# A transformer block on eight cores: rows in two halves from the last cross outputs through the feed-forward, and products of zeros at the outset

## Chip, cores and metric

The kernel runs on all 8 cores of one Trainium2 chip. Each core computes 512 of the 4 x 1024 rows; two cores share a batch. The time is the device time of the slowest core in microseconds, the median over executions.

## The reference

A block of a diffusion transformer on `x` (4, 1024, 256), with a condition vector and a context of 64 tokens. There are 16 heads of 64, a feed-forward of 1024 and rotary positions.

```python
attn_in = adaln(x, cond, ln1, g1, b1)        # ln(x) * w * (1 + cond @ gw + gb) + shift
x = attn(attn_in, attn_in, sa_*) + x         # self attention, all 1024 keys
cross_in = adaln(x, cond, ln1, g1, b1)
x = attn(cross_in, ln(context), ca_*) + x    # 64 keys
ffn_in = adaln(x, cond, ln2, g2, b2)
h = gelu(ffn_in @ ff_w1 + ff_b1)
x = h @ ff_w2 + ff_b2 + x
```

## The kernel before, in words

It is one program with a hand-written order for each engine; counters of semaphores tie them together. Columns are held transposed, [features, rows], with 512 own rows as four tiles of 128 (`QT = 4`). fp32 operands of the large products are split in a high and a low part, and three products of the parts are added (`split_products`). Heads go in pairs, `HP = 8` of them.

*Outset.* SyncE issues the loads in order: `x`, the condition, the gate vectors, the gate weights of the first modulation, identity, query and key weights, the other core's rows, value weights, tables. TensorE waits for the constants (memsets of VectorE and POOL), multiplies the gate weights with the condition (`gates(0)`, L387), transposes the normalised own rows (`turn(0)`, L401) and then interleaves projections of the first head pairs (L438) with the values (L422). VectorE normalises, turns the gate products into scale and shift (L1012), and makes the high and low columns (L1003, L969); ScalarE applies scale and shift (`modulate`, L764).

*Middle.* For eight head pairs: scores, exponentials on ScalarE (L826), products with the values, maxima on VectorE, row sums on POOL. Then the self output (L529).

*Cross stage.* For each head pair: query projection (L650), scores against 64 keys (L661), softmax on VectorE, ScalarE and POOL, transposed probabilities (`turn_probs`, L669), ScalarE's copy of them, and `cross_output` (L693), which adds the pair's share to four accumulators, one per row tile, of which each is a PSUM bank `acc(1, j)`. In the last rounds TensorE does, in this order, the output of pair t-2 and the transposes of pair t-1, and there is a single bank for transposes.

*Tail.* After the last output TensorE runs 16 fillers (`keep_warm`, L538: products of a weight tile into a bank that nobody reads), then `turn(3)`, then 5 more fillers. VectorE adds the accumulators to the rows and takes statistics tile by tile (`new_rows(1)`), POOL takes the power -1/2 (`power(3)`), VectorE normalises all four tiles, TensorE transposes, ScalarE modulates, VectorE makes high and low columns. In the feed-forward TensorE runs `hidden(i)` (L731, six products of 512 columns) two tiles ahead of `outer(i)` (L741, twelve products of 256 columns). ScalarE takes GELU and a copy, VectorE the low part (`h_lo`) of each hidden tile. At the end VectorE adds four row tiles and SyncE stores them.

```python
keep_warm(KEEP_WARM[1])      # 16
turn(3)
keep_warm(KEEP_WARM[2])      # 5
```

## Time and profile before

| | |
|---|---|
| median of 3 executions | 361.76 us (361.28 to 361.77) |
| profiled execution | 361.92 us |
| its slowest core (2): span | 360.1 us |
| spans of the eight cores | 357.4 to 360.1 us |
| granted TensorE clock, means of the cores | 0.998 to 1.000 |
| busy: PE, DVE, POOL, ACT | 93%, 68%, 50%, 45% |
| chain that ended last: PE, POOL, DVE, issue | 56%, 15%, 14%, 7% |

PE is TensorE, PEld its weight loads, DVE VectorE, ACT ScalarE, POOL GpSimd, SP SyncE. A product of fp32 operands that are not split shows as two passes in the profile, so 4 such products are x8. PE's busy share holds the fillers too, so it says nothing of useful work. A span runs from a core's first instruction to its last; the profiled execution's time is 1.8 us more. In a timeline row the first number is the start on the core, the second the duration; where instructions of one kind run together the row gives their count (x8) and the time from the first start to the last end, and a bracket gives the idle time of the engine ahead of them and what ended it.

### The profile page before, as it was taken

Reading aid. Unit: us, or ns where it says so; the run is one execution under the profiler, and the core shown is the slowest. Engines: PE = TensorE matmul, PEld = TensorE weight load, DVE = VectorE, ACT = ScalarE, POOL = GpSimd, SP = SyncE. Lnnn points to the kernel's source line nnn. Section 1 sums busy time; section 2 is a strip of 40 time slices with the busy share of each in tenths; the row PEclk is TensorE's granted clock in tenths of the full one; section 3 lists DMA queues with packets and bytes.
Section 4 is the critical chain, followed back from the end, with each engine's and each line's share of the span. In section 5 each row is a group of like instructions: output and inputs, shape, how many; then the busy total and the mean of one; then the engine's idle time right before and its main releaser. Section 6 shows DMA issues by size and latency. Waiting matters only on the chain.

```text
span 360.1 us, 4501 instructions; the slowest of 8 cores (357.4 to 360.1 us)
## 1 busy us (share of the span) xinstructions
PE 334.0 (93%) x1647; PEld 183.9 (51%) x1647; DVE 245.6 (68%) x332; ACT 163.0 (45%) x218; POOL 179.9 (50%) x128
## 2 busy tenths in 40 slices
PE   0799998999999999999999998989999999989996
PEld 0677764533433434434434423323494568776796
DVE  2466568866776886886876877669754899735523
ACT  1344534544544554463564455566214426231741
POOL 1033134379478487496596696840105529931200
PEclk9999999999999999999999999999999999999999
DMA  6762011041042142202101105410280222000001
GB/s 153 256 215 90 29 58 31 30 175 31 29 176 60 66 141 61 88 2 75 73 2 59 60 1 113 152 30 1 47 216 34 87 89 88 0 2 0 0 2 58
DMA packets 17345, 25.91 MB, mean 72 GB/s; under 512 B 4638, under 2 KB 10910, under 8 KB 16940
## 3 DMA queue, kind: packets, MB, share of 16 engines
q1 hardware_dynamic: 17324, 25.64, 22.2%
q8 instruction: 13, 0.21, 0.2%
q14 instruction: 8, 0.07, 0.1%
HBM read 16.40 MB, written 0.58 MB: 47 GB/s over the span
## 4 chain that ended last, share of the span: by engine, by line
PE 56%; POOL 15%; DVE 14%; issue 7%; ACT 4%; DMA 3%; SPq 1%; DVEq 0%; POOLq 0%; ACTq 0%
PE banks L488 10%; PE banks L474 8%; PE banks L438 8%; POOL z_swap L1295 6%; POOL sums L1295 5%; PE banks L422 4%; DVE turned L969 4%; PE banks L453 4%; DVE maxima L1069 4%; PE banks L529 3%; PE banks L731 3%; PE banks L741 3%; PE banks L468 2%; DMA gate_weights<-in_gate_w 2%; PE banks L693 2%
## 5 line engine op out<-in xcount | busy, mean ns | idle before, releaser
L1295 POOL TENSOR_TENSOR sums<-sums,probs 128x512 f32<-128x512 f32 x70 | 99.0, 1436 | 13.6 <-ACT probs L826 10.6
L1069 DVE TENSOR_REDUCE maxima<-banks 128x2 f32<-128x1024 f32 x64 | 78.1, 1223 | 33.5 <-PE banks L453 33.1
L826 ACT ACTIVATE probs<-banks 128x1024 f32<-128x1024 f32 x64 | 62.9, 1022 | 73.8 <-PE banks L474 73.8
L1295 POOL TENSOR_TENSOR z_swap<-z_swap,sin 128x512 f32<-128x512 f32 x24 | 39.0, 1641 | 58.9 <-DMA z_swap<-z 58.9
L474 PE MATMUL banks<-turned 64*128 64x512 f32 x256 | 63.6, 615 | 0.0
L488 PE MATMUL banks<-probs,values 128*64 128x512 f32 x256 | 63.0, 604 | 0.0
L453 PE MATMUL banks<-k_hi,q_hi 64*128 64x512 f32 x128 | 37.4, 585 | 3.7 <-DVE maxima L1069 3.7
L474 PEld LDWEIGHTS banks<-turned 64*128 64x128 f32 x256 | 22.0, 186 | 22.8 <-issue 22.8
L488 PEld LDWEIGHTS banks<-probs,values 128*64 128x64 f32 x256 | 15.6, 136 | 29.6 <-issue 27.3
L453 PEld LDWEIGHTS banks<-k_hi,q_hi 64*128 64x128 f32 x128 | 11.9, 184 | 36.8 <-issue 22.6
L969 DVE TENSOR_TENSOR turned<-z_swap,z 128x512 f32<-128x512 f32 (+1 forms) x16 | 22.1, 1382 | 7.9 <-POOL z_swap L1295 7.9
L1295 POOL TENSOR_TENSOR ln_rstd<-ln_var_eps,minus_half 128x4 f32<-128x4 f32 x4 | 4.1, 1021 | 44.1 <-DVE ln_var_eps L985 44.1
L756 ACT ACTIVATE z<-banks 128x512 f32<-128x512 f32 x24 | 14.4, 598 | 21.0 <-PE banks L438 21.0
L438 PE MATMUL banks<-xt_hi,wqk_hi 128*128 128x512 f32 x48 | 22.1, 460 | 1.6 <-DVE xt_hi L1003 1.4
L438 PE MATMUL banks<-xt_hi,wqk_lo 128*128 128x512 f32 x48 | 19.4, 403 | 0.0
L468 PE MATMUL banks<-neg_max,row_of_ones 32*128 32x512 f32 x128 | 16.1, 493 | 1.9 <-ACT probs L826 1.1
L969 DVE TENSOR_TENSOR sums<-sums,probs 128x1024 f32<-128x1024 f32 x13 | 15.9, 1224 | 2.6 <-POOL sums L1295 2.0
L693 PE MATMUL banks<-values_times_wo,cross_probs_turned 128*128 128x256 f32 x64 | 15.7, 388 | 2.1 <-ACT cross_probs_turned L756 2.1
L756 ACT ACTIVATE values<-banks 128x512 f32<-128x512 f32 x16 | 9.6, 598 | 17.5 <-PE banks L422 17.5
L438 PEld LDWEIGHTS banks<-xt_hi,wqk_hi 128*128 128x128 f32 x48 | 9.2, 191 | 16.0 <-issue 8.9
L969 DVE TENSOR_TENSOR z<-z,cos 128x512 f32<-128x512 f32 (+1 forms) x16 | 16.6, 1037 | 0.3 <-DMA z_swap<-z 0.3
L438 PE MATMUL banks<-xt_lo,wqk_hi 128*128 128x512 f32 x48 | 15.5, 404 | 0.0
(143 smaller groups left out, 571.5 us busy)
## 6 DMA issues: line engine op xcount, KB each, us to landing
z_swap<-z SPq DMA_DIRECT2D x16, 256.0 KB, 2.3
wqk_raw<-in_w_qk SPq DMA_DIRECT2D x8, 256.0 KB, 2.6
z_swap<-z SPq DMA_DIRECT2D x16, 128.0 KB, 2.0
w_raw<-in_ff_w SPq DMA_DIRECT2D x2, 1024.0 KB, 9.5
cross_z_swap<-cross_z SPq DMA_DIRECT2D x16, 128.0 KB, 2.0
divisor<-inv_d SPq DMA_DIRECT2D x14, 128.0 KB, 3.0
gate_weights<-in_gate_w SPq DMA_DIRECT2D x4, 256.0 KB, 6.3
wv_raw<-in_w_v SPq DMA_DIRECT2D x2, 512.0 KB, 8.0
```

Source lines behind the costliest of these rows:

```text
L422: mm = nc.tensor.matmul(bank(n % 2), x[:, k, key_cols(kt)], w[:, k], start=(i == 0), stop=(i == len(steps) - 1))
L438: mm = nc.tensor.matmul(bank(WORK), w[:, k, min(seg, 1)], x[:, k, seg_cols[seg]], start=(i == 0), stop=(i == len(steps) - 1))
L453: mm = nc.tensor.matmul(bank(scan_banks(p, n) + h), m.q_hi[p % 2][HEADS[h], qt * P:(qt + 1) * P], m.k_hi[p % 2][HEADS[h], half * HALF:(hal ...
L468: nc.tensor.matmul(bank(2 * b + h), m.row_of_ones[rows], m.neg[rows], start=True, stop=False, tile_position=(rows.start, 0))
L474: mm = nc.tensor.matmul(bank(2 * b + h), rotated_rows[HEADS[h], 1 + kt // QT, (kt % QT) * P:(kt % QT + 1) * P], rotated_rows[HEADS[h], 0], ...
L488: mm = nc.tensor.matmul(bank(O_BANK)[HEADS[h]], m.v[:, kt, dims], m.probs[(p * KT + kt) % PROBS][:, h], start=(kt == 0), stop=(kt == KT - 1))
L693: mm = nc.tensor.matmul(acc(1, j), m.cp_t[p][:, j * P:(j + 1) * P], m.folded[:, p], start=(p == 0), stop=(p == HP - 1))
L756: copy = lambda dst, src: nc.scalar.activation(dst, src, ACT.Copy)
L826: nc.scalar.activation(m.probs[n % PROBS][:].rearrange("p h n -> p (h n)"), banks[:, 2 * (kt % 2):2 * (kt % 2) + 2].rearrange("p h n -> p ...
L969: tensor = lambda out_, a, b, op: nc.vector.tensor_tensor(out_, a, b, op)
L1069: nc.vector.tensor_reduce(m.maxima[:, :, qt, half:half + 1], banks[:, scan_banks(p, n):scan_banks(p, n) + 2], AX.X, ALU.max) \
L1295: tensor = lambda out_, a, b, op: nc.gpsimd.tensor_tensor(out_, a, b, op)
```

## The change

Two parts, one at each end of the program.

At the outset a tile of zeros is made by VectorE ahead of the other constants, and TensorE multiplies it with itself 27 times before the gate products and 4 times after the first transposes. `x` and the gate weights are laid out on the host so that each partition reads one run; four gate loads become two, and the condition is a ninth vector of `gate_vec`.

At the end the rows go in two halves (`half_tiles(0)`: tiles 0 and 1, `half_tiles(1)`: 2 and 3). From head pair `HELD_FROM = 2` on, `cross_output` in the loop does the first half only. The second half's share follows after the loop, the last pair's after the first half's transposes. Norm, modulation and feed-forward are done by halves of 256 columns: 32 steps in place of 8 + 8, with three banks for hidden tiles instead of four. The 21 fillers before the feed-forward become 3.

```diff
-KEEP_WARM = (3, 16, 5)
+HELD_FROM = 2
+HQ = HALF // 2
+WARM_START = (27, 4)
...
+        self.zeros = at("zeros", 39, [HALF], F32R)
...
+    ff_acc = lambda j: bank((1, 2, 3, 0)[j])[:, 0:D]
+    ff_banks = (6, 4, 7)
+    half_tiles = lambda a: range(2 * a, 2 * a + 2)
+    half_cols = lambda a: slice(a * HQ, (a + 1) * HQ)
+    half_turned = lambda a, k: bank(4 + a)[:, k * HQ:(k + 1) * HQ]
...
-            sp.dma_start(m.x[:], by_rows("x", 2 * QT)[:, 0:QT]).then_inc(s.x_in.sem, 16)
-            sp.dma_start(m.cond[:], io["cond"]).then_inc(s.gate_in.sem, 16)
+            sp.dma_start(m.x[:], io["x"][:, 0:QT]).then_inc(s.x_in.sem, 16)
+            sp.dma_start(m.gate_w[:, 0:2], io["gate_w"][:, 0:2]).then_inc(s.gate_in.sem, 16)
             sp.dma_start(m.vec[:], io["gate_vec"]).then_inc(s.gate_in.sem, 16)
-            for n in range(2):
-                sp.dma_start(m.gate_w[:, n], by_rows(f"gate_w{n}", KD)).then_inc(s.gate_in.sem, 16)
...
             pe.wait_ge(*s.const.at(0))
+            keep_warm(WARM_START[0], m.zeros[:])
             gates(0)
             pe.wait_ge(*s.ident_in.at(0))
             turn(0)
+            keep_warm(WARM_START[1], m.zeros[:])
...
-                    cross_output(t - 2, range(QT - 1 if t == 2 else QT))
+                    cross_output(t - 2, range(QT - 1 if t == 2 else QT if t - 2 < HELD_FROM else 2))
...
-            keep_warm(KEEP_WARM[1])
-            turn(3)
-            keep_warm(KEEP_WARM[2])
+            for p in range(HELD_FROM, HP - 1):
+                cross_output(p, half_tiles(1))
+            turn_half(0)
+            cross_output(HP - 1, half_tiles(1))
+            keep_warm(3)
...
-                    mm = nc.tensor.matmul(bank(4 + i % 4), w[:, k, i * P:(i + 1) * P], x[:, k, 0:HALF], start=(n == 0),
-                                          stop=(n == len(steps) - 1))
+                    mm = nc.tensor.matmul(bank(ff_banks[n % 3])[:, 0:HQ], w[:, k, i * P:(i + 1) * P], x[:, k, half_cols(a)],
+                                          start=(c == 0), stop=(c == len(steps) - 1))
...
-            for i in range(TILES + 2):
-                if i < TILES:
-                    hidden(i)
-                if i >= 2:
-                    outer(i - 2)
+            for n in range(2 * TILES + 2):
+                if n == 5:
+                    turn_half(1)
+                if n < 2 * TILES:
+                    hidden(n)
+                if n >= 2:
+                    outer(n - 2)
...
+            nc.vector.memset(as_f32(m.zeros[:]), 0.0).then_inc(s.const.sem, 1)
             nc.vector.memset(m.ones[:], 1.0).then_inc(s.const.sem, 1)
...
+            half_rows(0)
+            half_columns(0)
+            half_rows(1)
+            for n in range(2 * TILES):
+                low_hidden(n)
+                if n == 4:
+                    half_columns(1)
+                if n == TILES + 2:
+                    dve.wait_ge(*s.ff_bias.at(0))
+                    for j in half_tiles(0):
+                        out_row(j)
+            for j in half_tiles(1):
+                out_row(j)
...
-            power(3)
-            pool.wait_ge(*s.ln_low.at(3))
+            for a in range(2):
+                pool.wait_ge(*s.f_var.at(a))
+                tiles = slice(2 * a, 2 * a + 2)
+                tensor(m.rstd[:, tiles], m.var_eps[:, tiles], m.minus_half[:, tiles], ALU.pow).then_inc(s.f_rstd.sem, 1)
+            pool.wait_ge(*s.ln_xn.at(3))
+            pool.wait_ge(*s.f_low.at(1))
             tensor(m.x[:], m.x[:], rows(m.b2), ALU.add).then_inc(s.ff_bias.sem, 1)
```

`half_rows(a)` adds two accumulators to their rows, takes statistics, waits for POOL's power and normalises. `half_columns(a)` waits for ScalarE's `modulate_half(a)` and makes high and low columns. `low_hidden(n)` is the subtraction for a hidden half tile; `outer(n)` waits for it. `turn_half(a)` transposes two tiles.

Three places of the order. First TensorE at the end, before: from the last output in the loop to the feed-forward. `values_times_wo` marks `cross_output`, `cq_hi` alone a filler, `ident_sb,xn` the transposes of the normalised rows, `w_hi` and `w_lo` the weights of the feed-forward.

```order
L669 MATMUL banks<-ident_sb,cross_probs_158 128x128 x4
L693 MATMUL banks<-values_times_wo,cross_probs_turned_167 128x256 x4
L538 MATMUL banks<-cq_hi 128x512 x16
L401 MATMUL banks<-ident_sb,xn_132 128x128 x8
L538 MATMUL banks<-cq_hi 128x512 x5
L731 MATMUL banks<-xt_hi,w_hi 128x512
L731 MATMUL banks<-xt_hi,w_lo 128x512
```

The same place in the change:

```order
L677 MATMUL banks<-ident_sb,cross_probs_158 128x128 x4
L701 MATMUL banks<-values_times_wo,cross_probs_turned_167 128x256 x2
L701 MATMUL banks<-values_times_wo,cross_probs_turned_162 128x256 x2
L701 MATMUL banks<-values_times_wo,cross_probs_turned_163 128x256 x2
L701 MATMUL banks<-values_times_wo,cross_probs_turned_164 128x256 x2
L701 MATMUL banks<-values_times_wo,cross_probs_turned_165 128x256 x2
L701 MATMUL banks<-values_times_wo,cross_probs_turned_166 128x256 x2
L735 MATMUL banks<-ident_sb,xn_132 128x128 x4
L701 MATMUL banks<-values_times_wo,cross_probs_turned_167 128x256 x2
L544 MATMUL banks<-cq_hi 128x512 x3
L761 MATMUL banks<-xt_hi,w_hi 128x256
```

Ten products of the held half stand where the 16 fillers stood, and four transposes where eight did.

VectorE at the same place, in the change, from the first half's additions to the low parts of the hidden tiles:

```order
L1014 TENSOR_TENSOR x_rows<-banks,x_rows 128x256 x2
L1019 BN_STATS ln_stats<-x_rows 128x6 x2
L1331 BN_AGGR ln_moments<-ln_stats 128x2 x2
...
L1014 TENSOR_TENSOR xt_lo<-y_133,xt_hi 128x256
L1014 TENSOR_TENSOR x_rows<-banks,x_rows 128x256 x2
L1019 BN_STATS ln_stats<-x_rows 128x6 x2
L1331 BN_AGGR ln_moments<-ln_stats 128x2 x2
L1334 TENSOR_SCALAR ln_var_eps<-ln_moments 128x2
L1339 TENSOR_SCALAR xn_132<-x_rows,ln_moments,ln_rstd 128x256 x2
L1014 TENSOR_TENSOR h_lo<-hidden,h_hi 128x256 x5
```

The second half's additions and norm now stand between the first half's columns and the first `h_lo`; before, all four tiles' norm came ahead of all columns, and `h_lo` followed the columns directly.

TensorE at the outset, in the change; before, rows two, three and five alone stood there.

```order
L544 MATMUL banks<-zeros 128x512 x27
L393 MATMUL banks<-gate_vec_sb,gate_weights 128x1 x8
L405 MATMUL banks<-ident_sb,xn_87 128x128 x8
L544 MATMUL banks<-zeros 128x512 x4
L442 MATMUL banks<-xt_hi,wqk_hi 128x512
```

Products of zeros stand ahead of the gate products and ahead of the first projection.

## Rows read from the trace of the kernel before

**Rows 1.** Timeline, core 2 then core 0: start us, us, engine, line, operation, out<-in.

```profile
62.09 1.92 ACT L826 ACTIVATE probs<-banks 128x1024 f32<-128x1024 f32 x2
...
356.05 1.43 DVE L969 TENSOR_TENSOR out_sb<-banks,x_rows 128x256 f32<-128x256 f32 x4 [1.23 <-PE banks L741]
...
58.92 1.92 ACT L826 ACTIVATE probs<-banks 128x1024 f32<-128x1024 f32 x2
...
352.87 1.43 DVE L969 TENSOR_TENSOR out_sb<-banks,x_rows 128x256 f32<-128x256 f32 x4 [1.23 <-PE banks L741]
```

**Rows 2.** Timeline of core 2, the outset.

```profile
0.91 0.17 DVE L1122 MEMSET row_max<- 128x128 f32 x1
...
10.81 3.54 PE L387 MATMUL banks<-cond_sb,gate_weights 128*128 128x1 f32 x16 [10.81 <-DMA gate_weights<-in_gate_w]
...
15.42 1.57 ACT L764 ACTIVATE y<-banks,mod_c,mod_a 128x512 f32<-128x512 f32 x2 [2.99 <-PE banks L401]
...
16.80 0.77 PE L438 MATMUL banks<-xt_hi,wqk_hi 128*128 128x512 f32 x1 [0.63 <-DVE xt_hi L1003]
...
19.65 0.78 PE L422 MATMUL banks<-wv_hi,xt_hi 128*128 128x512 f32 x1
...
23.09 0.48 PE L438 MATMUL banks<-xt_hi,wqk_hi 128*128 128x512 f32 x1
```

**Rows 3.** Timeline of core 2, the second gate products.

```profile
33.83 1.84 PE L387 MATMUL banks<-cond_sb,gate_weights 128*128 128x1 f32 x16
```

**Rows 4.** Timeline of TensorE on core 0, then on core 7.

```profile
14.50 0.77 PE L438 MATMUL banks<-xt_hi,wqk_hi 128*128 128x512 f32 x1 [0.63 <-DVE xt_hi L1003]
...
17.93 0.42 PE L422 MATMUL banks<-wv_lo,xt_hi 128*128 128x512 f32 x1
...
15.50 0.77 PE L438 MATMUL banks<-xt_hi,wqk_hi 128*128 128x512 f32 x1 [0.63 <-DVE xt_hi L1003]
...
21.05 0.63 PE L422 MATMUL banks<-wv_hi,xt_hi 128*128 128x512 f32 x1
21.48 0.48 PE L422 MATMUL banks<-wv_lo,xt_hi 128*128 128x512 f32 x1
```

**Rows 5.** Windows of core 2: us, engines' busy us (instructions), granted clock, DMA share, GB/s.

```profile
6.00:9.00 3.00, 0.00 (x0) 0.00 (x0) 1.76 (x10) 0.00 (x0) 1.02 (x1) 1.00 0.91 178
...
12.00:15.00 3.00, 3.00 (x16) 3.00 (x16) 0.57 (x6) 0.43 (x1) 0.00 (x0) 1.00 0.96 341
```

**Rows 6.** Chain that ended last, tail: start us, us, engine, out, line, count.

```profile
327.13 3.65 PE banks L538 x16
...
341.43 1.43 PE banks L741 x12
342.87 1.39 PE banks L731 x6
```

**Rows 7.** Timeline of core 2, the tail.

```profile
318.35 1.04 POOL L1295 TENSOR_TENSOR cross_probs<-cross_probs,cross_sum 128x512 f32<-128x512 f32 x1 [2.54 <-DVE cross_sum L1274]
...
318.90 1.59 PEld L693 LDWEIGHTS banks<-values_times_wo,cross_probs_turned 128*128 128x128 f32 x8 [0.93 <-ACT cross_probs_turned L756]
...
325.13 1.99 PE L693 MATMUL banks<-values_times_wo,cross_probs_turned 128*128 128x256 f32 x8 [0.69 <-ACT cross_probs_turned L756]
...
325.94 0.79 DVE L969 TENSOR_TENSOR x_rows<-banks,x_rows 128x256 f32<-128x256 f32 x2 [5.62 <-PE banks L693]
...
329.26 1.02 POOL L1295 TENSOR_TENSOR ln_rstd<-ln_var_eps,minus_half 128x4 f32<-128x4 f32 x1 [7.82 <-DVE ln_var_eps L985]
...
330.31 1.38 DVE L993 TENSOR_SCALAR xn<-x_rows,ln_moments,ln_rstd 128x256 f32<-128x256 f32 x4 [1.14 <-POOL ln_rstd L1295]
...
332.18 1.45 ACT L764 ACTIVATE y<-banks,mod_c,mod_a 128x512 f32<-128x512 f32 x2 [7.10 <-PE banks L401]
...
333.63 0.47 PE L731 MATMUL banks<-xt_hi,w_hi 128*128 128x512 f32 x1
...
356.51 1.83 SPq L375 DMA_DIRECT2D out_rows<-out_sb  x4
```

157 lines of the change are left out of this document (105 added, 52 removed).

## The prediction

> **What bounds the kernel now.** I first took the middle out of the question. On core 2, the slowest, the first exponential of the self attention starts at 62.09 us and the last four row additions at 356.05; on core 0 the same two starts are at 58.92 and 352.87 [rows 1]. The distances are 293.96 and 293.95 us. So what a core loses before the first exponential it carries to the end unchanged, and the change leaves that middle alone up to the cross stage. The sum has two terms: the outset and the tail.
>
> Outset, in the order of time [rows 2]. TensorE does nothing until the gate weights land at 10.81. Its 16 passes of the gate products take 3.54 us; the same 16 take 1.84 us at 33.83 [rows 3]. The first projection starts at 16.80, the first product of the values at 19.65, the next projection at 23.09. The first products lie 0.43 us apart (21.05 and 21.48 on core 7, [rows 4]), fillers later on 3.65/16 = 0.23 [rows 6]. That is the lower of TensorE's two levels (1.2 GHz) against the upper (2.4), although the column of the granted clock reads 1.00 there too [rows 5]. After the first projection product the fast spacing comes 3.5 us later on core 0 (14.50 to the row at 17.93, whose 0.42 us is between the two) and 6.1 us later on core 7 (15.50 to 21.48, 0.48 us) [rows 4].
>
> Tail [rows 6, 7]. Four tiles of one cross output are 8 passes and load their weights for 1.59 us, so 0.2 each. The last such group starts at 325.13; VectorE begins to add at 325.94; statistics, POOL's power (329.26), normalising (330.31), the transposes and ScalarE's modulation (332.18) follow one another, and the first feed-forward product starts at 333.63. TensorE meanwhile has only fillers, 3.65 us of them in one go. From there it is the bound: 12 outer passes take 1.43 us, 6 hidden ones 1.39, and that eight times each.
>
> **The outset, worked out.** The zero products wait for the new memset. A 128-column memset took 0.17 us [rows 2]; 512 columns cost 0.5 to 0.7, so they start near 1.7. From then until the fast spacing I take 3.5 to 6.1 us, as in rows 4. At 0.43 us slow and 0.228 fast (3.65/16, rows 6), 27 of them end at 1.7 + 3.5 + 18.9 x 0.228 = 9.5, or at 1.7 + 6.1 + 12.8 x 0.228 = 10.7. The time is that of the slowest of eight cores, so I take 10.6 rather than the middle.
> The gate weights should land before that. The input of 512 KB and the gate weights are now 4 KB runs in a partition instead of rows of 1 KB, and the tiny condition transfer is gone. Between 6 and 9 us the 16 DMA engines are 0.91 busy and move 178 GB/s; from 12 to 15 us, with more of the long runs among the packets, they are 0.96 busy and move 341 [rows 5]. The bounds for the landing are therefore 10.8 (no gain at all) and about 7.5 (the higher rate from the first transfer on). I take 8.7, which the zero products hide.
> By the Trainium skill (DMA: Bandwidth & Descriptors, Specifications), a transfer of 512 B is already enough for line rate, so that rows of 1 KB would lose nothing and the weights would not come sooner. The trace speaks against it as the whole story, with 178 against 341 GB/s at nearly the same busy share; by it the sum would be 0.2 us higher.
> Then, against core 2: gate products at 10.6 instead of 10.81, 0.2; 16 passes at the fast spacing, 3.54 - 1.84 = 1.7; ScalarE's modulation starts at 15.42, 1.07 after the passes end, waiting for slow transposes, and with fast ones VectorE's chain of small operations ends that wait about 0.8 after, 0.25; from the first value product to the next projection 3.44 us against 12 x 0.228 = 2.74, 0.7. The piece between the first projection and the first value product (2.85 us) is VectorE's casts and subtractions and stays. The four zero products after the transposes need 0.9 us and lie in the 2 us in which TensorE waits for the modulation: nothing. The merged transfers free SyncE's queue earlier: nothing, since what follows lands before it is read. **Outset: 2.85 us.**
>
> **The tail, worked out.** In the draining rounds TensorE does output, transposes, and then waits for ScalarE's copy. Halving the outputs of heads 2 to 7 in the loop takes 4 passes, 0.8 us, out of each round. Earlier ones pay nothing: POOL paces them. Three late rounds would give 2.4, but POOL's scaling of head 6 (318.35 + 1.04) is then what the transposes wait for and eats about 0.35. So the last looped output starts near 325.13 - 2.05 = 323.1, and VectorE, as before 0.81 later, at 323.9.
> VectorE's part before POOL was 3.3 us for four tiles (325.94 to 329.26), some 1.95 for two; POOL's power with its handing on 1.05; two of four normalised tiles 0.65. The first half is ready at 327.6. TensorE is through the 4 + 20 passes by 323.1 + 4.8 = 327.9, so the held-back outputs cover the norm almost exactly. Transposes, the last held output and three fillers bring it to 330.0. The modulation begins near 328.75; before, 1.45 us lay between its start and the first product (332.18 to 333.63), with half the columns some 1.1. So the **feed-forward begins at about 330.0 instead of 333.63: 3.6 us sooner.**
> What is late next is VectorE. Its queue has the second half's additions, statistics and normalising between the first half's columns and the first `low_hidden`. It finishes the columns near 330.75, then needs 1.85 us, waits 1.05 for POOL, normalises 0.65 and subtracts 0.4: 334.75. TensorE has run hidden tiles 0, 1 and 2 by 332.4 and stands before the first outer tile for **2.4 us**. ScalarE's table load falls inside. After that I see no stall: an iteration gives TensorE 1.42 us, ScalarE two half-wide operations of about 0.45, VectorE one of 0.4, and between a hidden tile and its outer tile lie 2.8 us.
> Remaining work at 334.8: 16 outer tiles of 1.43/2, 13 hidden of 1.39/2, four transposes of 0.45 together: 21.0 us, so TensorE ends near 355.8 to 355.9 instead of 357.0 (333.63 + 22.6 of work + 0.8 of waits). The price of a hidden pass of 256 columns is bounded below by half the 512 one, 0.116 us, and above by its own weight load, 0.19; I take 0.118, as the outer passes have the same shape and that spacing. That is 1.15. The last two stores also no longer queue behind two others: SyncE's four issues take 1.83 us for rows that come 0.36 apart, so the last starts about 0.3 sooner. **Tail: 1.4 us.**
>
> **Sum.** 2.85 + 1.4 = 4.25. The profiled execution took 361.92 us, 0.16 above the median of 361.76. 361.92 - 4.25 = 357.67; against the median 357.5, which is my number.
>
> **Rivals.**
> *Inputs no sooner.* The gate weights still land at 10.8 on the slowest core, whatever their shape, because they share the engines with 1 MB issued just after. For it speaks that busy shares were over 0.9 already; against it the two rates of rows 5. Only the 0.2 goes: 357.7.
> *The clock falls in the new stall.* TensorE stands still for 2.4 us in a stage where it never did before. If the products come back at the lower level and need the 3.5 to 6.1 us of rows 4 again, half of that is lost, 2.4: 359.9. For it: waits this long at the outset went with slow products. Against: it comes from dense work, and pieces of up to 0.9 us of waiting in the draining rounds left the passes at their 0.2 us.
> The Trainium skill says that activity releases the throttle and an idle stretch puts it back (TensorE: Matmul & The Clock Gate, HAM oscillation); whether this stall is enough for that, no row here shows.
> *Slower than before: zeros do not raise the clock.* Products of zeros may count for nothing. Then 27 x 0.43 keep TensorE until 13.3, the gate passes take 3.54 to 16.8, the transposes 1.9, the four further ones 1.7, and the first projection starts at about 20.5, 3.7 later than now; what follows is slow for as long as it is now. With the tail's 1.4 this is +2.3: 364.0. It decides for slower once the first projection starts later than 18.2, which is 16.80 plus the tail's gain. For it: no row shows a product of zeros. Against it: the fillers before the feed-forward multiply one unchanging tile and run at the fast spacing.
> *The tail gives nothing.* The half-wide pipeline has stalls that I do not see, or VectorE's late half takes longer: 358.9.
>
> **Chances and range.** Forecast 0.74, inputs no sooner 0.09, clock falls 0.07, tail gives nothing 0.05, zeros do not help 0.05. The forecast's own range is 355.9 (every core's clock up early, outset 3.7, tail 2.1) to 359.1. To hold 8 in 10 it goes from 355.9 to 359.5. A measurement of this kernel tells about 0.2%, 0.7 us, from no change. Slower by more than that 0.06, within it 0.03, faster 0.91.
>
> **What would show it.** First gate pass at 9.5 to 10.7 on every core, 16 passes in about 1.85 us, first value product near 17.4 on the slowest; first exponential near 59.2. In the tail: first hidden product about 6.1 us after VectorE's first addition instead of 7.7, fillers of 0.7 us in all, a gap of 2 to 3 us before the first outer product released by VectorE's `low_hidden`, then outer and hidden groups of six at 0.7 us. Wrong if zero products keep 0.43 us throughout, if products after the gap are twice as long, or if the distance from the first exponential to TensorE's last product does not fall by 1 to 1.3 us.

## The result, and the profile after

The changed kernel takes **364.6 us** (median of 4, 364.16 to 365.02), the one before 361.76 (361.28 to 362.35): ratio **1.0077, 95% interval 1.0059 to 1.0094**, slower. The forecast was 357.5, with a range that ends at 359.5. The profiled execution took 364.46 us, 2.2 more than its slowest core's span. In some executions, whatever the kernel, the cores of a whole die have a lower clock throughout; they are left out of every time and count here. These are the spans (the view of all cores):

```profile
core 0: 360.1 us, clock 0.994
core 1: 357.5 us, clock 0.995
core 2: 356.6 us, clock 0.995
core 3: 359.3 us, clock 0.991
core 4: 355.8 us, clock 1.000
core 5: 362.3 us, clock 0.991
core 6: 359.9 us, clock 0.991
core 7: 356.9 us, clock 1.000
```

The shortest core is faster than any was before (357.4 to 360.1) and the longest is slower. Over the four runs the 32 cores have a mean span of 359.0 us, hardly less than with the kernel before wherever the two were run together (359.2); but the slowest of eight stands on average 3.4 us above that, where it was 1.2 before. Only 4 of the 32 show a mean clock of 0.998 or more, and these span 356.3. So the work did become shorter on some cores, and something strikes the others one by one.

**Outset.** The timeline of core 5, the slowest (compare [rows 2, 3]; weight loads left out):

```profile
1.69 8.35 PE L544 MATMUL banks<-zeros 128*128 128x512 f32 x27 [1.69 <-DVE minus_half L1165]
9.88 1.84 PE L393 MATMUL banks<-gate_vec_sb,gate_weights 128*128 128x1 f32 x16
...
13.86 0.47 PE L442 MATMUL banks<-xt_hi,wqk_hi 128*128 128x512 f32 x1 [0.28 <-DVE xt_hi L1044]
...
16.46 1.06 ACT L791 ACTIVATE wv_hi<-wv_raw 128x1024 fp32r<-128x1024 f32 x1 [2.53 <-DMA wv_raw<-in_w_v]
...
18.90 0.50 PE L426 MATMUL banks<-wv_hi,xt_hi 128*128 128x512 f32 x1 [2.84 <-DVE wv_lo L1014]
...
19.86 0.63 PE L426 MATMUL banks<-wv_hi,xt_hi 128*128 128x512 f32 x1
20.29 0.63 PE L426 MATMUL banks<-wv_lo,xt_hi 128*128 128x512 f32 x1
```

The zero products do what they should: 27 in 8.35 us, the 16 gate passes in 1.84. The first projection comes at 13.86 instead of 16.80. Then ScalarE waits 2.53 us for the value weights, VectorE needs its low part from that, and TensorE stands for 2.84 us. From 19.86 the products lie 0.43 us apart, the lower level. The windows of the same core, with the granted clock third from the end, show it too:

```profile
16.00:18.00 2.00, 0.06 (x1) 0.00 (x0) 0.38 (x1) 1.06 (x1) 0.00 (x0) 1.00 0.89 242
18.00:20.00 2.00, 1.10 (x4) 0.91 (x5) 2.00 (x5) 0.00 (x0) 0.00 (x0) 0.87 0.88 278
20.00:22.00 2.00, 2.00 (x7) 1.51 (x6) 0.83 (x7) 0.62 (x2) 1.02 (x1) 0.50 1.09 368
```

First exponentials lie between 58.30 and 62.51 us (58.92 to 62.09 before): the fastest cores gained, core 5 lost. Core 3 lost the clock behind a wait of 1.79 us here, while core 0 waited 2.22 and kept it. On core 2 it fell earlier, at 13.0 us, just behind the gate passes and without any wait for the value weights; the same is seen in 12 other cores' profiles of e7, e8 and e12 to e16 (from 11.5 to 14.8 us).

**Tail.** The chain that ended last, core 5 (compare [rows 6, 7]):

```profile
332.37 0.66 DVE x_rows L1014 x2
333.03 0.66 DVE ln_stats L1019 x2
333.69 0.23 DVE ln_moments L1331 x2
...
334.19 0.71 POOL ln_rstd L1380
...
334.92 0.73 DVE xn L1339 x2
335.66 0.34 DVE h_lo L1014
...
336.05 0.98 PE banks L774 x6
337.02 1.24 PE banks L761 x6
338.27 1.28 PE banks L774 x6
339.55 1.13 PE banks L761 x6
340.68 0.72 PE banks L774 x6
```

The first outer product waits, as forecast, until VectorE has been through the second half's norm. Then six passes take 1.24 to 1.28 us instead of 0.72, for some 3.4 us. This happens on cores 0, 1, 3, 5 and 6, and not on 2, 4 and 7. From the second half's additions to the casts of that half it is 10.18 us on the five and 8.69 on the three: 1.5 us lost by the fall. But the three did not gain what was forecast either: from the first exponential to the end of TensorE's last product they take 294.6 to 294.9 us, and the kernel before took 294.9. The windows of core 5:

```profile
334.00:336.00 2.00, 0.24 (x3) 0.04 (x1) 1.19 (x5) 1.33 (x4) 0.70 (x1) 1.00 0.00 0
336.00:338.00 2.00, 1.96 (x12) 1.96 (x13) 0.66 (x2) 0.00 (x0) 0.00 (x0) 0.73 0.00 0
338.00:340.00 2.00, 2.00 (x12) 2.00 (x11) 0.43 (x1) 0.89 (x2) 0.00 (x0) 0.50 0.00 0
```

**Middle.** This was to stay as it was. From the first exponential to the first addition of the second cross outputs it took 263.7 to 263.9 us on every core before. Now it is 261.6 to 261.8 on cores 1, 3, 4 and 7 (the 2.05 us that the halved outputs were to save), but 262.4 to 262.6 on 0, 2 and 5, and 264.15 on 6. The timeline of core 6:

```profile
270.29 1.91 ACT L791 ACTIVATE w_hi<-w_raw 128x2048 fp32r<-128x2048 f32 x1 [9.65 <-DMA w_raw<-in_ff_w]
...
277.79 1.49 DVE L1044 CAST xt_hi<-y 128x512 fp32r<-128x512 f32 x1
...
279.33 0.50 PE L658 MATMUL banks<-xt_hi,cq_hi 128*128 128x512 f32 x1 [1.34 <-DVE xt_hi L1044]
...
281.08 0.63 PE L658 MATMUL banks<-xt_hi,cq_lo 128*128 128x512 f32 x1
```

The second feed-forward weights land late in that core's schedule, ScalarE's cast of them starts 211.8 us after its first exponential (208.0 to 210.4 before), the query projection waits 1.34 us, and there too the clock falls.

### The profile page after: what moved, and what is told of

It is laid out like the page before. It is cut to its first block, busy times and chain, and to the rows that moved or that the text cites. A ratio compares the mean times of both kernels' runs of the same rounds, so it can differ in the third digit from the quotient of the medians.

```text
span 362.3 us, 4664 instructions; the slowest of 8 cores (355.8 to 362.3 us)
## 1 busy us (share of the span) xinstructions
PE 338.4 (93%) x1708; PEld 189.9 (52%) x1708; DVE 250.0 (69%) x346; ACT 167.1 (46%) x236; POOL 179.8 (50%) x129
## 4 chain that ended last, share of the span: by engine, by line
PE 50%; DVE 16%; POOL 15%; issue 7%; DMA 6%; ACT 4%; SPq 1%; DVEq 0%; POOLq 0%; ACTq 0%
PE banks L492 9%; PE banks L478 7%; PE banks L442 7%; POOL z_swap L1380 6%; POOL sums L1380 5%; PE banks L426 5%; DVE turned L1014 4%; DMA wv_raw<-in_w_v 4%; PE banks L774 3%; PE banks L457 3%; DVE maxima L1110 3%; PE banks L533 3%; PE banks L761 3%; PE banks L472 2%; ACT probs L861 2%
## 5 line engine op out<-in xcount | busy, mean ns | idle before, releaser
L1380 POOL TENSOR_TENSOR sums<-sums,probs 128x512 f32<-128x512 f32 x70 | 98.4, 1427 | 14.5 <-ACT probs L861 11.5
L492 PEld LDWEIGHTS banks<-probs,values 128*64 128x64 f32 x256 | 15.6, 136 | 29.4 <-issue 26.9
L1380 POOL TENSOR_TENSOR ln_rstd<-ln_var_eps,minus_half 128x4 f32<-128x4 f32 (+1 forms) x5 | 4.5, 892 | 47.2 <-DVE ln_var_eps L1030 35.6
L791 ACT ACTIVATE z<-banks 128x512 f32<-128x512 f32 x24 | 14.3, 598 | 21.2 <-PE banks L442 21.2
L442 PE MATMUL banks<-xt_hi,wqk_hi 128*128 128x512 f32 x48 | 21.3, 444 | 2.0 <-DVE xt_hi L1044 1.8
L1014 DVE TENSOR_TENSOR h_lo<-hidden,h_hi 128x256 fp32r<-128x256 f32 x16 | 7.9, 508 | 12.8 <-ACT h_hi L791 12.8
```

What stands on the lines that cost most here:

```text
L442: mm = nc.tensor.matmul(bank(WORK), w[:, k, min(seg, 1)], x[:, k, seg_cols[seg]], start=(i == 0), stop=(i == len(steps) - 1))
L492: mm = nc.tensor.matmul(bank(O_BANK)[HEADS[h]], m.v[:, kt, dims], m.probs[(p * KT + kt) % PROBS][:, h], start=(kt == 0), stop=(kt == KT - 1))
L791: copy = lambda dst, src: nc.scalar.activation(dst, src, ACT.Copy)
L1014: tensor = lambda out_, a, b, op: nc.vector.tensor_tensor(out_, a, b, op)
L1380: tensor = lambda out_, a, b, op: nc.gpsimd.tensor_tensor(out_, a, b, op)
```

## The experiments

Theory A: two waits, that for the value weights and the new one in the tail, cost their length and, on some cores, the clock. Rivals: half-wide products are slower by themselves; the transfers don't matter. Two more came later, from the traces. Theory C: a core that starts early meets the load of the second feed-forward weights late, and the query projection waits for it. Theory D: the fetching of instructions holds up the small transfers of the middle.

Beside the ratio to the kernel before, the table has what the time alone hides. "Lower clock" counts the cores, over all executions of a kernel, whose mean clock is under 0.998, out of those above 0.98. A few of these lost the clock only behind TensorE's last product, where it costs nothing. "Span at full clock" is the mean of the others, "slowest" the mean of the slowest core. The kernel before stands at 359.0 to 359.2, slowest 359.9 to 360.5, lower clock 39 of 842. The span at full clock is that of a selected group: in e2's profile the cores that kept the clock had also started earlier (first exponentials at 59.0 to 60.7 us, against 60.8 to 61.7). So it overstates a gain, and what a stage gives is read from the traces.

| kernel | ratio (95%) | lower clock | span at full clock | slowest |
|---|---|---|---|---|
| the change | 1.0077 (1.0059 to 1.0094) | 28 of 32 | 356.3 | 362.4 |
| e1 outset only | 1.0031 (0.9972 to 1.0090) | 33 of 78 | 357.2 | 361.6 |
| e2 tail only | 1.0022 (1.0004 to 1.0040) | 39 of 68 | 357.9 | 360.7 |
| e3 tail, stall filled | none | 0 of 42 | 358.4 | 359.6 |
| e4 tail, low part first | 0.9960 (0.9937 to 0.9983) | 3 of 72 | 357.0 | 358.4 |
| e5 zeros only | 0.9988 (0.9973 to 1.0003) | 23 of 96 | 357.6 | 360.1 |
| e6 transfers only | 1.0008 (0.9994 to 1.0022) | 0 of 96 | 359.0 | 360.9 |
| e7 = e1, tables held | 0.9993 (0.9980 to 1.0006) | 40 of 92 | 358.0 | 360.3 |
| e8 = e4 + e7 | 0.9946 (0.9929 to 0.9964) | 20 of 48 | 356.1 | 358.2 |
| e9 = e5, cast later | 1.0148 (1.0129 to 1.0167) | 32 of 32 | none | 365.6 |
| e10 = e1, values filled | 1.0017 (0.9998 to 1.0037) | 29 of 96 | 358.5 | 361.0 |
| e13 = e4 + e5 | 0.9960 (0.9942 to 0.9978) | 33 of 102 | 355.8 | 358.2 |
| e14 = e5, ff load first | 0.9975 (0.9961 to 0.9990) | 15 of 92 | 357.5 | 359.4 |
| **e15 = e13, ff load first** | **0.9933 (0.9913 to 0.9953)** | 13 of 48 | 355.7 | 357.5 |
| e16 = e15, new transfers | 0.9992 (0.9968 to 1.0015) | 47 of 96 | 355.6 | 359.4 |
| e17 = e15, short zeros | 1.0136 (1.0109 to 1.0163) | 31 of 31 | none | 364.6 |
| e18 = e15, fewer short zeros | 0.9963 (0.9936 to 0.9989) | 64 of 68 | 357.1 | 358.1 |

**e1_outset_only**: the diff's parts for the outset (products of zeros, layouts and transfers), the tail of before.

> The kernel before with the outset of the change alone (products of zeros, gate weights in one transfer, x and the gate weights laid out by partition); the tail is as before. Theory A (the value weights land 1 to 3 us later than before, the engine waits for them, and on some cores the clock falls behind that wait): the first exponential comes at 58 to 59 us on most cores and at 60.5 to 62.5 on those whose clock falls, against 58.9 to 62.1 before, and the slowest core gains nothing: 361.2 to 362.6 us. Rival (the outset is sound, the loss is all in the tail): every core's first exponential by 59.5, time 359.0 to 360.0 us. In either case from the first exponential to the first addition of the second cross outputs it is 263.8 us, as before, on every core.

Cores without a fall span 1.9 us less than before (359.1 to 357.2), those with one as much as before (359.1). In the profiled execution the first product of the values waits 0.6 to 2.4 us on every core. On core 6 (2.10) the clock is 0.57 from 18 to 22 us and the first exponential comes at 61.05, against 59.16 on core 5, whose values began 0.4 later. The outset's part of theory A holds. The last line of the expectation does not: from first exponential to addition it is 263.8 on five cores, 264.3 to 264.8 on three.

**e2_tail_only**: the reverse, the change's tail with the outset of before.

> The changed kernel with the outset of the kernel before (no products of zeros, old transfers and layouts); the tail is that of the change. Theory A (the wait of 2 us before the first outer product lets the clock fall on most cores, which costs 1.5 us and turns a gain of 1.0 into a loss of 0.5): 361.8 to 362.8 us, rows with 0.41 us for a pass after that wait on at least one of the slow cores. Rival 1 (the tail is sound, the loss is all in the outset): 360.4 to 361.0 us. Rival 2 (the feed-forward in halves is slower by itself, by its narrower passes and its more numerous waits, whatever the clock does): 362 us or more also on cores whose clock does not fall.

362.8, the upper end of theory A's range. By the trace the tail gains less than I had taken: on cores whose clock held, TensorE's last product comes only 0.1 to 0.2 us sooner after the first exponential than before, and the stores save 0.3 to 0.4 more. So about 0.5 us are gained, and the fall costs 1.5 on the cores that have it.

**e3_fill_stall**

```
                 if n < 2 * TILES:
                     hidden(n)
+                if n == 2:
+                    keep_warm(8)
                 if n >= 2:
                     outer(n - 2)
```

> The kernel of e2_tail_only with eight products into a bank that is free there (nothing reads them), just ahead of the first outer product, so that TensorE works through most of the 2 us in which it waited. The wait for VectorE is the same. Theory A (the loss of the tail is the clock's): the clock stays at its upper level on every core behind that place, the slowest core is 1.3 to 1.7 us faster than in e2_tail_only where that one's clock fell, time 360.4 to 361.0 us. Rival 2 (half-wide products slower by themselves): same as e2_tail_only within 0.3 us.

No core of 42 has a lower clock any more (39 of 68 in e2). The wait for VectorE is the same, and with products in it the clock holds: the fall came from TensorE standing still there, not from half-wide products. The two times are 361.46 and 362.02, 0.5 to 1 above the expectation. The fillers are not the reason. Cores of e3 at full clock take 33.02 us from the first addition to the last product, those of e2 without a fall 33.01. The expectation took the tail's gain as 1.0 us, where it is 0.5.

**e4_low_first**

```
                 nc.vector.tensor_scalar(m.var_eps[:, tiles], ...)
+                if a == 1:
+                    low_hidden(0)
                 dve.wait_ge(*s.f_rstd.at(a))
...
             for n in range(2 * TILES):
-                low_hidden(n)
+                if n:
+                    low_hidden(n)
```

> The kernel of e2_tail_only with one step of VectorE moved: the low part of the first hidden tile ahead of its wait for the second half's reciprocal deviation, so that it stands behind the two additions and the statistics of the second half but not behind its two normalisations. The first outer product then waits some 1.2 us less (about 0.8 instead of 2.0 us). Theory A: with the shorter wait the clock falls on fewer cores or none, and the tail is shorter by up to 1.2 us on every core: 359.6 to 361.0 us. Rival 2: 0 to 0.6 us less than e2_tail_only. Should the clock fall as often as in e2_tail_only, it is not the length of this one wait that decides.

The timeline of core 5 in e4:

```profile
331.89 0.17 DVE L1338 TENSOR_SCALAR ln_var_eps<-ln_moments 128x2 f32<-128x2 f32 x1
331.96 0.42 DVE L1013 TENSOR_TENSOR h_lo<-hidden,h_hi 128x256 fp32r<-128x256 f32 x1
...
332.44 0.39 PE L773 MATMUL banks<-w_hi,h_hi 128*128 128x256 f32 x1 [0.25 <-DVE h_lo L1013]
...
332.97 0.74 DVE L1345 TENSOR_SCALAR xn<-x_rows,ln_moments,ln_rstd 128x256 f32<-128x256 f32 x2 [0.59 <-POOL ln_rstd L1381]
```

VectorE used to wait for POOL with `low_hidden` behind it; now it subtracts in that time. The first outer product waits 0.25 us, and the clock falls on 3 cores of 72. It starts 9.39 us behind the first addition instead of 10.94, and the last product ends 1.3 us sooner than on e2's cores without a fall, so 1.8 us are gained on the kernel before. Moving one instruction turns +0.2% into -0.4%.

**e5_zeros_only** and **e6_transfers_only** take the outset apart: `keep_warm(27)` and `keep_warm(4)` with the new memset alone, or the layouts and merged transfers alone.

> The kernel before with the products of zeros alone: transfers, layouts and tail are those of before. Theory A (the products of zeros save time while they last, and it is the new transfers that bring the value weights late): value weights land as before, about 8 us after their issue, yet the engine is there 2 us sooner and waits for them 0 to 1.5 us; first exponentials 1 to 2 us earlier than before; cores without a fall of the clock span 357.2 to 358.2 us (359.1 before), fewer cores with a fall than the 33 of 78 of e1_outset_only. Rival (the wait comes from being early, not from the transfers): the wait for the value weights and the falls are as frequent as in e1_outset_only, spans the same as there within 0.3 us.

> The kernel before with the new transfers and layouts alone: no products of zeros, tail as before. Theory A: the value weights land 9.5 to 11 us after their issue instead of 8.0, as in the changed kernel, so about as late as they are needed by the slower outset; the first exponentials are within 0.5 us of before, time 361.0 to 362.6 us. Rival (the transfers are faster by themselves, as their long pieces would let one think): gate weights and x sooner than before by over 0.5 us, time below 361.3 us.

The value weights land 9.1 to 10.8 us after their issue in e5 and 10.7 to 12.8 in e6 (before: 9.1 to 10.7). The new transfers' value weights are issued 1.0 us sooner (3.7 against 4.7) and land no sooner: ScalarE's cast starts at 15.6 us on average in e6, 14.8 in e5, 15.5 before. The gate weights themselves did land sooner, at 5.9 to 8.0 us against 8.0 to 10.7, but the gate passes then wait for the small `gate_vec`, issued behind them, and start at 8.7 us on average against 9.4. `x` landed later (5.2 to 6.5 us against 4.2 to 5.6). So e6's rival is right on the gate weights alone, and the new transfers gain nothing (1.0008). In e5 TensorE is early all the same and waits 0.6 to 1.5 us on every core; on four of them the value weights had landed before ScalarE was ready for them. So the rival of e5 holds in part: some wait comes from being early, the longer ones from the transfers (23 falls of 96 against 33 of 78).

**e7_tables_held**

```
             sp.dma_start(m.wv_raw[0][:], ...)
-            sp.dma_start(m.cos[:], ...)
-            sp.dma_start(m.sin[:], ...)
 ...
+            sp.wait_ge(*s.x_other_in.at(0))
+            sp.dma_start(m.cos[:], ...)
+            sp.dma_start(m.sin[:], ...)
             qk_weights(1)
```

> The kernel of e1_outset_only with the loads of the two rotation tables (0.5 MB each, first read at 26 us) moved behind the small loads of the context and held until the second part of x has landed, some 8 us later than there. Theory A (the value weights land late because the tables' loads share the transfer engines with them): the value weights land by 13 us, no wait for them, no fall of the clock there; spans 356.5 to 357.5 us on nearly every core, time 359.0 to 360.0 us. Rival (they land late for another reason, the layout or the eight cores' common load): the wait stays at 0.6 to 2.4 us, time within 0.5 us of e1_outset_only. A cost could be the second pair's weights and the tables, which come later: a wait at 22 to 30 us.

A miss: the cast starts at 14.9 on average (15.2 in e1), not at 13. The tables' loads are at most a small part of the lateness. What else makes them late stays open. On its cores 3 and 4 the middle took 267.7 and 267.6 us, the longest of all; on core 4 a wait of 1.65 us at 274.5, for the context's keys, was followed by a fall.

**e8_held_and_low_first**: both in the changed kernel.

> The changed kernel with both repairs: the tables' loads held as in e7_tables_held, and the first low part of the hidden tiles ahead of the second half's normalisation as in e4_low_first. Theory A: both gains of the change come through when neither wait lets the clock fall: spans of 355 us (359.1 before, 1.9 to 2.5 less at the outset, 2.1 less in the tail), time 357.3 to 358.8 us, ratio 0.987 to 0.992. Rival (the gains don't add, because the outset's lead is lost in the middle): spans 356.5 us or more, time 359.5 us or more.

The rival's time, 360.3. At full clock its cores span 0.9 less than e4's (356.1 against 357.0); of that nearly nothing reaches the slowest core (358.2 against 358.4).

**e9_cast_later**: in e5, ScalarE's `high(s.w2, ...)` moved behind `modulate(2)`, GpSimd's `low(s.w2, ...)` behind the product of `c_z_sw`.

> The kernel of e5_zeros_only with the split of the second feed-forward weights moved: ScalarE's high part behind the modulation for the cross queries, GpSimd's low part behind the product of the context's swapped keys (before, both stood ahead of these). Theory C (a core that starts early meets this load relatively late; the cast of 1.9 us then holds up the context's keys and the modulation behind it, the query projection waits 1.34 us, and on some cores the clock falls there): from the first exponential to the first addition of the second cross outputs it is 263.5 to 263.9 us on every core (263.6 to 265.1 in e5_zeros_only), fewer cores with a fall of the clock than its 23 of 96, mean span of a core 357.3 to 357.9 us (358.1 there). Rival (the long middle has another cause, such as the small transfers of the sums, so that the cast doesn't matter): same spread and span as e5_zeros_only within 0.2 us.

It told nothing of theory C, since it made a collision of its own. The timeline of its core 5:

```profile
281.95 5.05 POOL L1302 TENSOR_TENSOR w_lo<-w_raw,w_hi 128x2048 fp32r<-128x2048 f32 x1
...
282.58 5.69 DVE L975 TENSOR_TENSOR ctx_keys<-ctx_z,ctx_z_swap 64x512 f32<-64x512 f32 x2
```

The two additions took 1.41 us together before. GpSimd's long subtraction now lies on them, TensorE runs dry for 5.4 us, and every core's clock falls. It is the same on all eight cores.

**e10_values_filled**: in e1, `keep_warm(6, m.zeros[:])` ahead of the first values.

> The kernel of e1_outset_only with six products of zeros between the first projection and the first products of the values, where TensorE waits 0.6 to 2.4 us for the value weights; the wait itself stays. Theory A (at the outset it is the wait that lets the clock fall on some cores): no clock at its lower level between 17 and 24 us on any core, fewer cores with a fall than 33 of 78; mean span of a core 357.0 to 357.9 us (358.2 there), slowest core 359.5 us or less on average (361.6 there). Rival (the falls come from elsewhere, the query projection above all): as many falls, time as in e1_outset_only.

The clock is 1.00 from 12 to 26 us on all eight cores of the profiled execution, although core 7 still waits 1.69 us. So theory A holds for that place. But 29 of 96 cores show a fall elsewhere (core 4 behind a wait of 2.04 us at 58.5), and there is no gain. The fillers cost a little, and the middle is 264.3 to 266.2 us on every core, where e1 had 263.8 to 264.8; why, stays open.

**e11_all_old_transfers**, **e12_all_new_transfers**: the changed kernel with e4, e9 and e10, one with each set of transfers.

> The changed kernel with four repairs: the first low part of the hidden tiles ahead of the second half's normalisation (e4), the split of the second feed-forward weights later (e9), six products of zeros ahead of the values (e10), and the transfers and layouts of before. If what these runs show adds up (outset about 1.3 us, tail 2.1 us less, hardly a fall of the clock), spans are 355.0 to 356.3 us, time 358.0 to 359.3 us, ratio 0.988 to 0.993, the fastest so far. Rival (each repair only uncovers the next wait): 360 us or more, as e8_held_and_low_first.

> The kernel of e11_all_old_transfers with the transfers and layouts of the change, so that these two differ by them alone. Theory A (the new transfers gain little and spread the cores more, as the value weights land later on some): time 0 to 0.8 us more than e11_all_old_transfers. Rival (with no fall of the clock the longer pieces pay): 0.3 us less or more than that.

Both carry e9's collision: ratios 1.0085 (1.0068 to 1.0101) and 1.0115 (1.0090 to 1.0140), a fall on every core. e12 is 1.1 us slower than e11: theory A's sign for the transfers, beyond its range.

**e13_zeros_and_low_first** and **e14_ff_load_first**. The second one's diff, in e5:

```
-            sp.wait_ge(*s.pv.at(HP - 1, 2))
+            sp.wait_ge(*s.pv.at(HP - 1))
+            sp.dma_start(m.w2_raw[:], ...)
             sp.dma_start(m.wo2[:], ...)
...
-            sp.wait_ge(*s.pv.at(HP - 1))
-            sp.dma_start(m.w2_raw[:], ...)
```

> The changed kernel with the transfers and layouts of before, the products of zeros kept, and the first low part of the hidden tiles ahead of the second half's normalisation. If the gains of e5_zeros_only (mean span of a core 1.1 us less than before) and e4_low_first (2.1 us less) add up: mean span 356.0 us, time 359.0 to 359.8 us. Rival (the outset's lead does not come through to the slowest core, as in e8_held_and_low_first): 360.2 to 360.8 us.

> The kernel of e5_zeros_only with one change of order on SyncE: the second feed-forward weights' load issued ahead of the cross attention's output weights and the two biases instead of behind them (those are read 20 us later). Theory C (this load, late against a core that started early, holds up ScalarE and with it the query projection): the weights land some 2 to 4 us sooner, ScalarE's cast of them starts at most 209 us after the first exponential on every core (up to 211.7 in e5_zeros_only), no wait of 1.3 us before the query projection anywhere, and cores without a fall of the clock have a mean span 0.2 to 0.4 us shorter than 357.65; mean of the slowest core 359.3 to 359.9 (360.1 there). Rival (the length of the middle comes from elsewhere): span within 0.1 us of e5_zeros_only's.

e13: 360.8, the rival by a hair; mean span 356.2 as forecast, but the slowest 2 us above it. e14 against e5, core 1, the cast and the wait that it led to; first e5:

```profile
271.80 1.91 ACT L762 ACTIVATE w_hi<-w_raw 128x2048 fp32r<-128x2048 f32 x1 [9.38 <-DMA w_raw<-in_ff_w]
...
280.84 0.50 PE L656 MATMUL banks<-xt_hi,cq_hi 128*128 128x512 f32 x1 [1.34 <-DVE xt_hi L1009]
```

then e14, in which the query projection has no such wait:

```profile
261.46 1.92 ACT L761 ACTIVATE w_hi<-w_raw 128x2048 fp32r<-128x2048 f32 x1
```

In e14 the cast starts 202.2 to 204.8 us after the first exponential on all cores, and none waits 1.3 us before the query projection. The slowest core is 0.7 us faster, the span at full clock 0.17 shorter, which is nearer to the rival's 0.1 than to the 0.2 to 0.4 expected, and the intervals of e14 and e5 overlap. So the wait is gone, as theory C has it, and what that is worth in time is not clear of the noise. In the profiled executions the wait occurs on one core each of the change, e1, e5, e7, e8, e10 and e13, always with a cast 211.3 us or more behind the first exponential. Yet cores 2 and 5 of e14 still need 264.9 and 264.7 us from first exponential to addition: there is one more cause.

**e15_ff_load_and_low_first**, **e16_same_new_transfers**: the changed kernel with e4 and e14's order of loads, with the old transfers and with the new.

> The kernel of e13_zeros_and_low_first with the order of loads of e14_ff_load_first. Theory C: 0.2 to 0.8 us faster than e13, 358.2 to 359.4 us, the fastest of all. Rival: same as e13 within 0.2 us.

> The kernel of e15_ff_load_and_low_first with the transfers and layouts of the change. Theory A (the new transfers gain nothing, they only spread the cores more): 0 to 0.8 us more than e15. Rival (the longer pieces pay once nothing else is in the way): 0.3 us less or more than that.

e15 is the fastest of all: 359.9 us, 0.7% under the kernel before and 1.4% under the change by the two ratios. It is 0.9 under e13, with intervals that overlap, and misses its own range by 0.5. e16 is 1.6 us slower than e15, with the same span at full clock (355.6) and 47 lower clocks of 96 against 13 of 48. So the new transfers are a loss, and only through single cores.

One more thing strikes single cores. In e15's profile the slowest is core 2 (357.2), whose last store takes 3.6 us to land; those of core 6 take 1.8. The DMA views of core 2 from 353.1 to 356.8 us, with one packet of a queue that the profile calls instruction, then of core 6:

```profile
q8 instruction: 1, 0.02, 1.8%
...
out_rows<-out_sb SPq DMA_DIRECT2D x1, 128.0 KB, 3.6
...
out_rows<-out_sb SPq DMA_DIRECT2D x4, 128.0 KB, 1.8
```

Ten last stores in the profiles of e8, e13, e15 and e16 are so late (3.4 to 4.1 us), each with such a packet 0.4 to 1.7 us behind the issue, and each costs its core some 1.8 us.

**e17_forty_more**, **e18_ten_more**: e15 with 12 wide and 55 short products of zeros, or 24 and 13, instead of 27 wide ones.

```
+            for _ in range(SMALL_START):
+                nc.tensor.matmul(bank(3)[:, 0:DH], m.zeros[:, 0:P], m.zeros[:, 0:DH], ...)
```

> The kernel of e15_ff_load_and_low_first with 12 wide products of zeros and 55 short ones (64 columns) instead of 27 wide ones: about the same time, 80 more instructions on TensorE. Theory D (instruction fetches, one in some 26 us, hold up the round trip of the reciprocal sums when they fall within 1.4 us behind its issue; in e15 they stand at 0.3 to 3.4 us behind the issue of most rounds): 80 instructions at some 0.1 us each move them 8 us ahead, clear of all rounds but none or one; those transfers land in 1.4 to 1.5 us in nearly every round of every core (11 of 56 took 3 us or more in e15), and from the first exponential to the first addition of the second cross outputs it is 261.6 to 261.9 us on every core. Time 358.6 to 359.7 us. Rival (the slow rounds come with the earlier start, or with another load): as many slow rounds as in e15, 7 or more.

> As e17_forty_more, with 24 wide and 13 short products: 20 more instructions than e15, which moves the fetches some 2 us ahead. Theory D: the fetches of the third, fourth and fifth rounds on record then stand at the issue of the transfer or just behind it, so more rounds are slow than in e15, 12 or more of 56, the third and fourth above all, other rounds than in e15 (there the first, third and fifth of seven); time 359.5 to 361 us. Rival: the same rounds as in e15, and as many.

What theory D rests on is this. After each pair of heads 4 KB of reciprocals go out and come back. SyncE's queue on core 5, before and in e5; between its first and second row lies the landing:

```profile
215.99 0.33 SPq L348 DMA_DIRECT2D inv_d<-compact_sums  x1
217.43 1.11 SPq L351 DMA_DIRECT2D divisor<-inv_d  x2
```

```profile
213.86 0.33 SPq L350 DMA_DIRECT2D inv_d<-compact_sums  x1
217.41 1.11 SPq L353 DMA_DIRECT2D divisor<-inv_d  x2
```

1.4 us against 3.5. In that stretch (213.8 to 217.5 us) the DMA view of e5 has, beside the small packets, one packet of that same queue:

```profile
q8 instruction: 1, 0.02, 2.2%
```

There are 13 such packets in the program, 0.21 MB together, some 26 us apart. On core 5 of the kernel before none falls between issue and landing; in e5 two do, and these are the two slow rounds.

The count over the profiled executions: rounds over 2.5 us are 0 of 280 in the five kernels without products of zeros (before, e2, e3, e4, e6), and 11 to 17 of 56 in each of the thirteen with 27 wide ones ahead of the gate products and 4 or 10 behind. Every one of the 188 slow rounds, over all kernels and cores, has a packet 0.75 to 2.6 us behind its issue (all but two within 1.6); without one in the 3 us behind its issue no round takes more than 2.1 us. But 57 rounds with a packet so placed were not slow, all of them fifth rounds: the packet is needed, and is not enough. In e17, 80 instructions more, it is **0 of 56**. The packets on core 0 are now 7 to 10 us ahead of the first five rounds and 17 ahead of the last; the sixth has one right ahead of it (244.75 us, the issue at 244.96) and takes 1.6 to 2.0 us on the eight cores. e18 has 13 of 56, mostly the third and fifth (e15: 12, spread over the first five): as many as forecast, but hardly more than e15, so it decides nothing, and my account of which rounds are slow in e15 was wrong.

e17 alone doesn't exclude the rival that slow rounds come with an early start, for its cores start at 63.1 to 67.6 us, later than any others. The kept traces do: core 5 of the change starts at 62.51, later than every core of the kernel before, and has three slow rounds; core 0 before starts at 58.92 and has none.

The Trainium skill (Runtime: NRT & Kernel Launch, Instruction fetch mechanics) says that an engine's instructions are refilled in blocks of 256 through a DMA queue of its own, at a cost that is mostly hidden; the spacing fits, and here it is not hidden. On cores 0, 2 and 5 of the change the fifth round takes 3.3 to 4.8 us, and from the first exponential of the last pair but one to that of the last it is 22.7 us instead of 21.9: 0.8, the whole of core 5's loss in the middle. Core 6 has a slow fifth round too, and 21.9 all the same, so that a slow round costs time on some cores only; what decides is not shown.

As a kernel e17 is a failure (1.0136), for a reason of its own. Windows of its core 0, TensorE alone:

```profile
8.00:10.00 2.00, 2.00 (x20) 1.00 0.94 283
10.00:12.00 2.00, 2.00 (x15) 0.72 1.00 309
12.00:14.00 2.00, 2.00 (x12) 0.50 0.98 337
```

The clock falls in the midst of the short products, which lie 0.09 us apart, with the engine busy all the time by the profile. The first exponential is some 7 us late on six cores and 4 on two. In e18 the clock falls too, on all eight cores of the profile, between 11.5 and 14.3 us and for some 3.4; its 0.9963 is short of e15.

## Why the prediction was wrong

The account for the slowest core of the profiled execution, 364.46 against a forecast of 357.67 for it, 6.8 us: first exponential 62.51 instead of 59.2, 3.3; middle 262.6 instead of 261.8, 0.8; from the addition to the end of the last product 34.5 instead of 31.95, 2.6; from there to the end of the span 0.1 less; outside the span 0.3 more.

- **Zero products raise the clock: right.** They end at 10.0 us on core 5, the gate passes take 1.84 us, and the first projection comes 2.9 us sooner than on core 2 before. The rival that they don't is out.
- **"Nothing, since what follows lands before it is read": wrong, the first failed step.** The value weights were at most 0.16 us late before, and a lead of 2.9 us makes them the bound. Of the outset's 2.85 us at most 1.9 are left in the spans (e1 at full clock), 1.5 with the old transfers (e5), and on core 5 of the change, behind the fall, nothing. I had read what a row waited for, and not by how little it was not waiting.
- **Long runs land sooner: right only for the gate weights.** They landed at 5.9 to 8.9 us, about as forecast (8.7), and the zero products hid it. What stands behind them came no sooner: the value weights took longer from issue to landing (e6), and the new transfers cost 1.6 us where all else is equal (e16). The two rates of [rows 5] were no measure of the run's length. The rule of the Trainium skill that I set aside (DMA: Bandwidth & Descriptors, Specifications) was the better guide.
- **The clock falls in the new stall: a rival given 0.07, and it is what happened.** The stall was forecast at 2.4 us and was 1.8 by the trace, with the first outer product 10.94 us behind the first addition, 10.85 forecast. Lost by the fall are 1.5 us, where I had 2.4. My argument against it came from pieces of 0.9 us. And a chance per core isn't the chance for the time: at 39 of 68 cores (e2), nearly every execution has it on some core.
- **The tail's 1.4 us: mis-sized, even without a fall.** Cores whose clock held reach TensorE's last product 0.1 to 0.2 us sooner (1.15 forecast) and save 0.3 to 0.4 at the stores: 0.5 in all. By the prediction's own sign (a distance less by 1 to 1.3) it was wrong. The term that failed is the remaining work behind the stall: 21.0 us forecast, 22.07 on core 4, of which the outer tiles take 12.16 (11.44 forecast) and the hidden ones 9.56 (9.04). Its words have 0.118 us for a hidden pass, its sum 0.116. The save in the rounds (2.05) is as forecast. The first hidden product came 6.85 us behind the first addition instead of 6.1, which cost nothing, as the first outer product waited for VectorE in any case.
- **The middle stays unchanged: wrong.** An earlier core meets a load that comes no earlier (the query projection's wait of 1.34 us on core 6, with a fall behind it, in a middle 2.4 longer; e14 removes the wait). And instructions added ahead of it put fetches behind the issue of round trips (the 1120 rounds; e17): 0.8 us on core 5. I had taken one number for a law because it was the same on two cores.

So the slowest core lost by a wait, two falls and a fetch. Open are why the value weights land at about 15 us whatever is issued beside them, why the clock falls on one core and not on another behind the same wait, and why six cores' middle in e17 is 0.2 to 1.7 us longer than on the other two.

## What to carry to other kernels

Before a stage is shortened, list what arrives just in time behind it: the gain ends there, and the new wait can cost more than its length, because TensorE can come back at half its clock. An engine that waits for another should have the next engine's work ahead of that wait in its queue (one subtraction moved: 0.6% of the time between e2 and e4). On eight cores look at the spread, not at the mean: what hits each core now and then hits the slowest nearly always.

## What was unexpected of the hardware

- TensorE's clock fell to its lower level behind waits of 1.8 to 2.8 us, on some cores and not on others. At the outset of the change core 0 waited 2.22 us and kept it, core 3 waited 1.79 and lost it; behind the tail's wait of 1.8 us five cores of eight lost it.
- It also fell within 55 products of 64 columns without a gap (e17: 0.72, then 0.50), and on 13 cores behind the 16 gate passes of one column.
- A 4 KB round trip takes 1.4 us. Of 1120, 188 took 2.8 to 4.8, mostly 3.0 to 3.6, and each of these had a 16 KB packet of instructions behind its issue; 57 had one and were not slow. Ten last stores took 3.4 to 4.1 us instead of 1.8 in the same way. The number of instructions ahead moves these packets (e17).
- GpSimd's subtraction of 5.05 us beside VectorE's two additions stretched these from 1.41 to 5.69 us (e9).
